# Cross-attention over four batches: queries and first-head keys of the next batch loaded inside the running batch

### What is the reference?

```python
xn = layernorm(x)                       # B=4, T=256, C=256
q, k, v = xn @ Wq, ctx @ Wk, ctx @ Wv   # ctx: B=4, S=4096, C=256
# L0: RMS norm and rotation of q and k in each head; L1: a bias by distance
att = softmax(q @ k.T) @ v              # per batch and head; L2: softmax over the queries, then over keys
x = x + att @ Wo
```

### Which lines change?

Three things change. First, the load of the next batch's queries and head-0 keys leaves `output_product` and goes into the attention phase before it: the queries are loaded in SP's program at head 2, the keys at head 15, once the last even store has landed (`first_heads_stored`) and head 13 has been scored; at the phase's end SP waits for both. Second, for this there are two query stacks, used by turns, and head h of batch b uses key slot (h + b) % 3, so that head 0 of the next batch falls into the slot that head 13 left. Third, the phase ahead of batch 0 goes: `project_first` loads the queries of batch 0 after the first key stores, and the head-0 keys after the last even store, and waits for both at its end. To make room in SBUF, the context chunks of `NextKeys` are put where the transposed activations `xnT` lay, which nothing reads by then.

The diff, cut to its core (`attend_by_key` changes as `attend_context` does, with the new loads placed behind the store of the unit before):

```diff
--- before.py
+++ after.py
@@ project_first, SP
                                 sp.dma_start(columns.rearrange("d h n -> h d n"), parts[:, i % 2, part, :]).then_inc(
                                     stored[i % 2], 16)
-                for slot in range(2):
-                    sp.wait_ge(stored[slot], 16 * earlier(units + slot))
+                    if c - 2 == QC:
+                        for slot in range(2):
+                            sp.wait_ge(stored[slot], 16 * earlier(VU + slot))
+                        sp.dma_start(first[1][0:SHIFT], first[0]).then_inc(first_in, 16)
+                sp.wait_ge(stored[0], 16 * earlier(units))
+                load_keys(sp, keys, kstack, 0, 0, first_in)
+                sp.wait_ge(stored[1], 16 * earlier(units + 1))
+                sp.wait_ge(first_in, 16 * (1 + KEY_DMAS))
@@ NextKeys
-        self.ctx, self.rest, self.parts = sb([P, 2, CT, KC]), sb([P, 2, KC]), sb([P, 2, 3, KC], BF16)
+        self.ctx = core.xnT[:, :, :].rearrange("p a (k n) -> p a k n", k=CT)
+        self.rest, self.parts = sb([P, 2, KC]), sb([P, 2, 3, KC], BF16)
...
+    def first_heads_stored(self, sp):
+        sp.wait_ge(self.stored[0], 16 * (self.units // 2))
@@ load_keys
-        sp.dma_start(kstack[first * D:(first + count) * D, h % 3, :], src).then_inc(landed, 16)
+        sp.dma_start(kstack[first * D:(first + count) * D, slot, :], src).then_inc(landed, 16)
@@ attend_context, SP
-                load_keys(sp, keys, kstack, 1, k_in[1])
+                load_keys(sp, keys, kstack, 1, slot(1), k_in[1])
...
                     if h + 2 < H:
                         if h >= 1:
                             sp.wait_ge(qk, EU * h)
-                        load_keys(sp, keys, kstack, h + 2, k_in[(h + 2) % 3])
+                        load_keys(sp, keys, kstack, h + 2, slot(h + 2), k_in[(h + 2) % 3])
+                    if following and h == 2:
+                        sp.dma_start(following[2][0:SHIFT], following[0]).then_inc(following_in, 16)
+                    if following and h == H - 1:
+                        new.first_heads_stored(sp)
+                        sp.wait_ge(qk, EU * (H - 2))
+                        load_keys(sp, following[1], kstack, 0, slot(H), following_in)
                     if new:
                         if (h + 1) % CT == 0 and (h + 1) // CT + 1 < new.chunks:
                             new.load_chunk(sp, (h + 1) // CT + 1)
                         new.store(sp, h)
                 if new:
                     new.all_stored(sp)
+                if following:
+                    sp.wait_ge(following_in, 16 * (1 + KEY_DMAS))
@@ output_product
-        if first:
-            @block.sync
-            def _(sp):
-                queries, keys, qstack, kstack = first
-                sp.dma_start(qstack[0:SHIFT], queries).then_inc(landed, 16)
-                load_keys(sp, keys, kstack, 0, landed)
-                sp.wait_ge(landed, 16 * (1 + KEY_DMAS))
@@ context_attention
+        qstacks, att, attT = [sb([P, H, T], BF16) for _ in range(2)], sb([P, T // P, C]), sb([P, CT, T])
...
         def attend_batch(b, coming):
+            slot = lambda h: (h + b) % 3
+            following = (queries_of(b + 1), keys[b + 1], q97[(b + 1) % 2]) if coming else None
...
-        with phase(core, "landed") as (block, landed):
-            @block.sync
-            def _(sp):
-                sp.dma_start(qstack[0:SHIFT], of_batch(0)[0]).then_inc(landed, 16)
-                load_keys(sp, keys[0], k97, 0, landed)
-                sp.wait_ge(landed, 16 * (1 + KEY_DMAS))
```

More of the change, by code:

```diff
@@ L1853, in part_columns, with project_first @@
     return dest[:, f * P:(f + 1) * P, c * KC:(c + 1) * KC].rearrange("s p n -> p s n")
-def project_first(core, wq, queries, q_rope, scale, wk, wv, context, keys, v, k_rope):
+def project_first(core, wq, queries, q_rope, scale, wk, wv, context, keys, v, k_rope, first, kstack):
     nc, ps = core.nc, core.ps
@@ L2212, in low_parts, with load_keys @@
                                 ALU.subtract).then_inc(self.low_done, 1)
-def load_keys(sp, keys, kstack, h, landed):
+def load_keys(sp, keys, kstack, h, slot, landed):
     for part, (first, count) in enumerate(K_RUNS):
         src = keys[part, h * D:(h + 1) * D, :].unsqueeze(0).to_broadcast([count, D, S])
-        sp.dma_start(kstack[first * D:(first + count) * D, h % 3, :], src).then_inc(landed, 16)
+        sp.dma_start(kstack[first * D:(first + count) * D, slot, :], src).then_inc(landed, 16)
 KEY_DMAS = len(K_RUNS)
@@ L2227, in keys_loads, with attend_context @@
     return h // 3 + (h % 3 != 0)
-def attend_context(core, keys, v, qstack, kstack, bias, att, coming=None):
+def attend_context(core, keys, v, qstack, kstack, slot, bias, att, coming=None, following=None):
     nc, ps = core.nc, core.ps
@@ L2256, in attend_context @@
         with phase(core, "k_a", "k_b", "k_c", "scored", "max_done", "neg_done", "neg_row", "shift_done", "qk",
[L2257 removed]
+                   "exp_done", "pv", "taken", "out_ready", "inv_done", "out_done", "cleared", "following_in",
                    *(NextKeys.NAMES if coming else ())) as (
                 block, k_a, k_b, k_c, scored, max_done, neg_done, neg_row, shift_done, qk, exp_done, pv,
[L2260 removed]
+                taken, out_ready, inv_done, out_done, cleared, following_in, *next_sems):
             k_in = (k_a, k_b, k_c)
@@ L2296, in guard @@
                     mm = nc.tensor.matmul(ps[:, 4 + g % 2, :], qstack[0:SHIFT, h, t * P:(t + 1) * P],
-                                          kstack[0:SHIFT, h % 3, kc * KC:(kc + 1) * KC], start=True, stop=True,
+                                          kstack[0:SHIFT, slot(h), kc * KC:(kc + 1) * KC], start=True, stop=True,
                                           skip_group_check=biased)
@@ L2517, in _, with output_product @@
                         new.low_parts(pool, u)
-def output_product(core, att, attT, wo, b, first=None):
+def output_product(core, att, attT, wo, b):
     nc, ps = core.nc, core.ps
     QT = T // P
-    with phase(core, "turned", "copied", "ready", "landed") as (block, turned, copied, ready, landed):
-        if first:
-            @block.sync
-            def _(sp):
-                queries, keys, qstack, kstack = first
-                sp.dma_start(qstack[0:SHIFT], queries).then_inc(landed, 16)
-                load_keys(sp, keys, kstack, 0, landed)
-                sp.wait_ge(landed, 16 * (1 + KEY_DMAS))
+    with phase(core, "turned", "copied", "ready") as (block, turned, copied, ready):
         @block.tensor
@@ L2558, in _, with attend_by_key @@
                 nc.vector.tensor_tensor(x, ps[:, 2 + t:3 + t, 0:C], x, ALU.add)
-def attend_by_key(core, keys, v, qstack, kstack, att, coming=None):
+def attend_by_key(core, keys, v, qstack, kstack, slot, att, coming=None, following=None):
     nc, ps = core.nc, core.ps
@@ L2574, in attend_by_key @@
         with phase(core, "k_a", "k_b", "k_c", "max_done", "qk", "exp_done", "z_done", "v_scaled", "pv",
-                   "taken", "out_ready", "inv_done", "out_done", "cleared", *(NextKeys.NAMES if coming else ())) as (
+                   "taken", "out_ready", "inv_done", "out_done", "cleared", "following_in", *(NextKeys.NAMES if coming else ())) as (
                 block, k_a, k_b, k_c, max_done, qk, exp_done, z_done, v_scaled, pv, taken, out_ready, inv_done,
-                out_done, cleared, *next_sems):
+                out_done, cleared, following_in, *next_sems):
             k_in = (k_a, k_b, k_c)
@@ L2762, in context_attention @@
         context = lambda b: (lambda i: d["ctxT"][b, :, i * KC:(i + 1) * KC].rearrange("(k p) n -> p k n", p=P))
+        qstacks, att, attT = [sb([P, H, T], BF16) for _ in range(2)], sb([P, T // P, C]), sb([P, CT, T])
+        k97, q97 = kstack[0:ROWS], [q[0:ROWS] for q in qstacks]
+        queries_of = lambda b: queries[:, :, :, b * T:(b + 1) * T].rearrange("s d h n -> (s d) h n")
         with ExitStack() as early:
@@ L2768, in context_attention @@
                        + ([(eps[:, :], 1e-6)] if rope else []))
[L2769 to L2773, removed]
+            project_first(core, wq, queries, q_rope, scale, wk, wv, context(0), keys[0], values[0], k_rope,
+                          (queries_of(0), q97[0]), k97)
         def attend_batch(b, coming):
+            slot = lambda h: (h + b) % 3
+            following = (queries_of(b + 1), keys[b + 1], q97[(b + 1) % 2]) if coming else None
             if by_key:
-                attend_by_key(core, keys[b], values[b % 2], q97, k97, att, coming)
+                attend_by_key(core, keys[b], values[b % 2], q97[b % 2], k97, slot, att, coming, following)
             else:
-                attend_context(core, keys[b], values[b % 2], q97, k97, tiles, att, coming)
-            output_product(core, att, attT, wo, b, of_batch(b + 1) if coming else None)
-        with phase(core, "landed") as (block, landed):
-            @block.sync
-            def _(sp):
```

(5 more changed lines are left out.)

8 lines of the change are left out of this document (4 added, 4 removed).

### What did one profiled run look like?

One profiled execution on the slowest core, in us unless ns is written; L12 is line 12 of the kernel. 1 busy time (PEld: TensorE's weight loads), 2 busy tenths in 40 slices (PEclk: granted clock), 3 DMA queues, 4 the chain that ended last, 5 costly groups with the idle time before them and its releaser, 6 DMA issues. The chain is left out here.

```text
span 7432.2 us, 101220 instructions
## 1 busy us (share of the span) xinstructions
PE 6070.9 (82%) x35500; PEld 3372.3 (45%) x35500; DVE 4219.6 (57%) x8493; ACT 3221.3 (43%) x7821; POOL 1042.3 (14%) x1122
## 2 busy tenths in 40 slices
PE   6798898969288369898898897878777898987887
PEld 3344443423155235454445554333333565556754
DVE  8777686839311236565573332878878444634631
ACT  3566565520033125454453111989889224532211
POOL 4222221004333420000000002101000000001100
PEclk9999999979599689999998898999988777998998
DMA  3323222130288432222210113322321000022100
GB/s 110 90 74 91 75 84 65 56 105 0 91 258 258 132 113 81 71 75 79 66 50 30 37 37 98 96 80 79 96 65 53 16 1 6 1 77 68 49 21 24
DMA packets 281228, 550.03 MB, mean 74 GB/s; under 512 B 29726, under 2 KB 186788, under 8 KB 261908
## 3 DMA queue, kind: packets, MB, share of 16 engines
q1 hardware_dynamic: 262388, 493.46, 22.0%
q0 software_dynamic: 18336, 50.09, 1.9%
HBM read 414.73 MB, written 128.75 MB: 73 GB/s over the span
## 5 line engine op out<-in xcount | busy, mean ns | idle before, releaser
L2413 DVE TENSOR_REDUCE t<-banks 128x1 f32<-128x512 f32 x2048 | 1373.3, 690 | 367.3 <-PE banks L2296 302.9
L2501 ACT ACTIVATE t<-banks 128x1024 f32<-128x1024 f32 x1024 | 1043.5, 1024 | 788.6 <-PE banks L2325 783.7
L2729 ACT ACTIVATE t<-banks,t 128x256 f32<-128x256 f32 x2048 | 938.1, 556 | 111.9 <-DVE t L2666 90.1
L2296 PE MATMUL banks<-t 96*128 96x512 bf16 x2048 | 800.5, 396 | 184.1 <-PEq L66 140.8
L2666 DVE TENSOR_REDUCE t<-banks 128x4 f32<-128x1024 f32 x512 | 623.6, 1219 | 94.7 <-PE banks L2612 54.2
L2342 PE MATMUL banks<-t 128*17 128x256 f32 x8192 | 642.2, 385 | 20.8 <-ACT t L2501 17.5
L2325 PE MATMUL banks<-t 97*128 97x256 bf16 x4096 | 650.7, 273 | 0.0
L2729 ACT ACTIVATION_READ_ACCUMULATOR t<-banks,t 128x1 f32 x2048 | 523.2, 289 | 0.0
L2325 PEld LDWEIGHTS banks<-t 97*128 97x128 bf16 x4096 | 390.6, 98 | 256.9 <-issue 112.2
L2296 PEld LDWEIGHTS banks<-t 96*128 96x128 bf16 x2048 | 199.0, 97 | 636.1 <-DVE t L2413 334.1
L2625 PE MATMUL banks<-t 128*17 128x256 f32 x4096 | 323.3, 401 | 155.4 <-DVE t L2677 104.4
(11 more groups left out here) (418 smaller groups left out, 10046.6 us busy)
## 6 DMA issues: line engine op xcount, KB each, us to landing
t<-in_L_ffn_w SPq DMA_DIRECT2D x127, 640.0 KB, 4.7
scratch_k<-t SPq DMA_DIRECT2D x192, 384.0 KB, 15.1
t<-scratch_k SPq DMA_DIRECT2D x192, 384.0 KB
t<-in_ctxT SPq DMA_DIRECT2D x128, 512.0 KB, 15.6
t<-scratch_k SPq DMA_DIRECT2D x192, 256.0 KB
t<-scratch_k SPq DMA_DIRECT2D x192, 128.0 KB
t<-in_L_ffn_w SPq DMA_DIRECT2D x18, 1024.0 KB
t<-in_c_rope_k SPq DMA_DIRECT2D x32, 512.0 KB, 16.9
```

What stands on the lines that cost most here:

```text
L2296: mm = nc.tensor.matmul(ps[:, 4 + g % 2, :], qstack[0:SHIFT, h, t * P:(t + 1) * P], kstack[0:SHIFT, h % 3, kc * KC:(kc + 1) * KC], start=T ...
L2413: nc.vector.tensor_reduce(gm[:, h % 2, g // NK, g % NK:g % NK + 1], ps[:, 4 + g % 2, :], AX.X, ALU.max).then_inc(max_done, 1)
L2501: nc.scalar.activation(p[:, i % 3, :].rearrange("p (b t) -> p b t", b=2), ps[:, 2 * (i % 2):2 * (i % 2) + 2, :], ACT.Exp).then_inc(exp_don ...
L2729: nc.scalar.activation(p[:, i % SL, j * T:(j + 1) * T], ps[:, 2 * (i % 3) + j // 2, (j % 2) * T:(j % 2 + 1) * T], ACT.Exp, bias=nm[:, i % ...
```

### How long did it take before?

| | |
|---|---|
| time, median of 3 runs | 7425.77 us (7422.8 to 7432.54) |
| the profiled execution's own time | 7433.97 us |
| its span, first to last instruction | 7432.2 us |
| mean granted TensorE clock | 0.902 |
| PE / DVE / ACT / POOL busy | 82% / 57% / 43% / 14% of the span |
| DMA, mean over the span | 74 GB/s |

### What happened to the run time?

Run time went down by 1.5%.

| | before | after |
|---|---|---|
| time, median of 4 runs | 7429.16 us (7422.8 to 7436.31) | 7318.14 us (7309.22 to 7326.7) |
| the profiled execution's own time | 7433.97 us | 7326.7 us |
| its span | 7432.2 us | 7324.9 us |

The ratio is 0.985, with a 95% interval of 0.9833 to 0.9867: 111 us less by the medians, 107.3 by the two profiled executions. The forecast was 7315, in 7300 to 7334.

A forecast was written before the change was run, and what follows sets the result against it. The prediction took waits for key and query loads at the seams between phases as the bound. 108.7 + 15.0 - 8 - 3 - 1.5 = 111.2 us gained, giving 7315 us, in 7300 to 7334.

The forecast's parts named there:

- The nine seams: Between batches within each layer: of VectorE's 115.9 us of barrier waits, 7.2 stay and 108.7 go.
- the fourth batch shows what stays: Each layer's last batch, with no load in its output product: 1.0 us stays per first-layer seam, 0.7 in the others.
- The load under the end of the batch: Early keys at batch ends: 1 us late in each of three first-layer seams, 3 us together; nothing lost in other layers.
- a sign of being wrong: At the batch's end: SP waiting for the new keys by several us would show the forecast wrong.
- The query load behind the third head's keys: In running batches: head five's keys 0.5 us late in each of three second-layer batches, 1.5 us; other layers nothing.
- The starts: Ahead of each layer's first batch: 3.5, 5.1 and 6.4 us gained as the load phase goes, together 15.0 us.
- the lone load's 16.2 us: Time of a key load alone, from a first-layer fourth batch, used for the loads at starts and batch ends.
- 8 us for queries inside the projection: Second and third layers' projections: the query load delays stores that ScalarE waits for, costing 4 us each.
- the wait moves to the end of the batch: Rival: keys land later than counted at batch ends in the first and third layers; 7327 to 7337 us, chance 0.12.
- The clock: Rival: without TensorE's idle time, batches after nine seams start at the upper clock, each gaining about 2 us; chance 0.08.
- Doesn't do what it says: Rival: the wait reappears whole at the batch's end because SP issues the keys late; 7419 to 7430 us, chance 0.03.
- Slower: Rival: at batch ends, keys land more than 12.1 us after VectorE is done at nine seams; 7437 us, chance 0.02.

The follow-up runs named there:

- e4: The changed kernel with the next batch's queries loaded in the output product again, only the keys early; 7319.27 us.
- e5: The changed kernel with the next batch's head-0 keys loaded in the output product again, only the queries early; 7412.76 us.
- e3: The changed kernel with the next batch's head-0 keys issued after the last store has landed, not the last even one; 7398.03 us.
- e8: The kernel before, its three key DMAs reading each block from another place instead of one place several times; 7427.8 us, one run.
- e2: The changed kernel with each key load as six DMAs of 16 rows in place of three with copies outermost; 7278.92 us.

### Why was the prediction right, point by point?

**The nine seams**: 108.7 us forecast, 108.7 read from the rows above. The argument, that the fourth batch shows what stays, held: 2.4 us stayed in each layer, where 3.0, 2.1 and 2.1 were forecast. That the sums agree to the tenth is luck. The working had both loads going together; `e4` and `e5` show that moving the keys was enough.

**The load under the end of the batch**: 1 us of lateness was forecast for each seam of the first layer, none for the others. SP's timeline there, in the changed kernel:

```profile
525.53 0.36 SPq L2099 DMA_DIRECT2D scratch_k<-t  x1
528.12 1.85 SPq L2229 DMA_DIRECT2D t<-scratch_k  x3
540.07 0.36 SPq L2099 DMA_DIRECT2D scratch_k<-t  x1
```

The keys go out 2.6 us after the store's issue, as worked out. What ends late is store 15 behind them, as feared: SP waited 5.3 us for it in this batch, to 545.8, and VectorE had finished at 545.31. TensorE's barrier waits ahead of the three output products of the first layer show the price, in the kernel after

```profile
PE banks L2548 <- PEq L66: 6.0, 3, 2.6
```

and in the kernel before

```profile
PE banks L2538 <- PEq L66: 4.8, 3, 1.6
```

so 1.2 us in three seams against 3 forecast. In the second and third layers these waits are unchanged (4.8 and 4.2 us), as forecast. SP's waits of up to 6.0 us at the batches' ends are what the forecast would have taken for a sign of being wrong; they cost next to nothing, because the batch's own work ends at nearly the same time.

**The query load behind the third head's keys**: 1.5 us forecast in the second layer, nothing seen. TensorE waits for keys in a running batch only some 18 us after its start, so for head one, for example in the second layer's first batch:

```profile
2713.55 0.39 PE L2314 MATMUL banks<-t 96*128 96x512 bf16 x1 [2.04 <-DMA t<-scratch_k]
```

Such waits were there before; none stands at head five.

**The starts**: 15.0 us forecast for the loads, 10.8 read from VectorE's waits. The term was mis-sized by the lone load's 16.2 us. SP at the second layer's start:

```profile
2675.18 2.18 SPq L1908 DMA_DIRECT2D scratch_k<-t  x2
2677.74 1.96 SPq L2229 DMA_DIRECT2D t<-scratch_k  x3
2695.82 0.40 SPq L2090 DMA_DIRECT2D xn_feat<-in_ctxT  x1
```

From the load's issue to the next phase are 18.1 us (18.1 and 18.7 in the other two layers), so some 17.3 for the load, which starts beside the last store. Against it stood 8 us for queries inside the projection. ScalarE's waits for stores there, in the changed kernel, did not grow as I had said they would:

```profile
  DMA scratch_k<-t: 63.0, 20
```

That was the wrong step in the working: the wait through which the load was to cost 8 us did not grow, and what the ten traces leave of the cost is some 4 us, in a place that no row names. From barrier to barrier, projection and loads together, the three starts took 395.1 us before and 388.6 after: 6.5 less, where 15.0 - 8 = 7.0 were forecast. So the net is right because two errors of some 4 us each cancel, one of too much gain and one of too much loss. That is luck.

**The rivals**: *the wait moves to the end of the batch* was real in place, but 1.2 us in size; `e3` shows what it costs once the load goes out 14 to 15 us later. *The clock* brought nothing: the nine batches behind a seam, barrier to barrier, took 2559.3 us before and 2561.0 after, where this rival wanted 18 less. The reason is not only the one given. Windows of the changed kernel around the first seam (the number ahead of the DMA share is the granted clock):

```profile
549.00:553.00 4.00, 3.78 (x8) 2.53 (x8) 0.61 (x2) 0.00 (x0) 0.00 (x0) 0.50 0.00 0
554.00:558.00 4.00, 2.81 (x7) 0.53 (x7) 3.81 (x7) 0.00 (x0) 0.00 (x0) 0.83 0.67 212
558.00:562.00 4.00, 3.72 (x6) 1.43 (x6) 1.53 (x3) 0.00 (x0) 0.00 (x0) 0.50 1.01 222
```

The idle time is gone and the clock still goes to its lower level of 1.2 GHz in the output product, and again a few us into the batch. *Doesn't do what it says* holds for half of the change, the early queries of the next batch, which gain nothing and cost nothing. *Slower* did not come up.

**The sum**: barrier to barrier, in the two profiled executions, the nine seams are 109.7 us shorter (167.5 to 57.8) and the three starts 6.5; the twelve batches are 5.5 longer, 1.2 of it the lateness above, and all the rest of the program 3.4 longer, which gives the 107.3 of the spans. The last two are within what equal work shows: `e8`, with loads of the same shape as the kernel before, has twelve batches 8.5 us shorter than that. So the mechanism and the large term were right; that the medians differ by 111.0 us, against 111.2 forecast, is closer than the terms deserve.

### What carries over to other kernels?

Before a transfer is moved, ask why it takes as long as it does: a load that keeps 16% of the DMA engines busy may allow another shape, and here that alone, six DMAs in place of three, gave nine tenths of the gain, some of it in places that the move doesn't reach, and with the move more than either. When two loads share a wait, move one at a time: the one that ends first may be hidden already, as the queries were here, and its buffers are then spent for nothing. And the cover of an early load is counted from the event that lets it start (here a store's landing) to the end of the work above it, not from its line in the program.

### What was not expected of the hardware?

The forecast knew that the key load sits on few DMA engines; what it did not expect is the price. A DMA's outermost dimension decided how much of the DMA engines it used: 3, 2 and 1 blocks outermost gave 51 GB/s over 16 us, and reading distinct blocks in place of copies changed nothing in the time (`e8`); six DMAs of 16 rows and a store beside them gave 148 GB/s over 8 us, one DMA of 96 rows 193 GB/s over 4. The Trainium skill's page "DMA: Bandwidth & Descriptors", section "Why a DMA increments its semaphore by 16 and not by 1", states this rule, and the traces agree in kind (shares of 0.06 to 0.22 against 0.82 and 0.87). A store issued behind such a load lands late: the batches' last stores took SP up to 6.0 us, against 2.2 in the kernel before and 2.3 in `e2`, where the key load ahead of them is six DMAs. That it waits for the engines that it shares with the load is the likely reason; no trace shows it engine by engine.
